# Row offsets of an adjacency list taken from accumulated squares, with the scans, the row test and two gate products rearranged

### What is the reference?

```python
agg = jnp.einsum('ij,jh,ijh->ih', adj, node_features, T)
gi = agg @ w_ih.T + b_ih
gh = node_features @ w_hh.T + b_hh
r = sigmoid(ir + hr); z = sigmoid(iz + hz)
nn_ = tanh(in_ + r * hn)
x = layernorm(x + (1 - z) * nn_ + z * x)
# then a graph attention of 4 heads over the same adjacency:
energy = where(adj > 0, leaky_relu(s_src[:, :, None] + s_dst[:, None, :]), NEG_INF)
x = layernorm(x + softmax(energy) @ h)
```

### What was edited?

Five things. (1) A row's degree is no longer the last element of its scan: ScalarE squares the tile, keeps the result in half precision as `adj16`, and the accumulated sum of squares is the degree (`tot_in[:, 0]`). The offsets come from float32 matmuls, are copied by ScalarE into `row_at`, and for tiles 1 to 3 two further products scaled by -32 are made. (2) The scans of tiles 1 to 3 begin at the row's offset, so that `positions` only multiplies by `adj16`. (3) The row one-hot of tiles 1 to 3 is no longer a clamp and a comparison on VectorE: ScalarE takes two tanh of the slots, steep and centred at the row's first and last slot, and VectorE compares them. (4) Adjacency tile 1 is loaded from ScalarE's queue, the node features second on SyncE's, and the biases later. (5) Two of the three recurrent products (`hidden`) are cut in halves and stand among the selections, `source_rows` is cut likewise, the third chunk group's source features precede the flag, and edge indices are handled chunk by chunk (ten steps for seven). The exactness of the flag's test changes to match: the sum of offsets and squares is compared with the sum of the scans' last elements. The splitting of the features into three bfloat16 parts loses its two ScalarE casts: the parts are read as the upper halves of float32 values.

```diff
-IDX = ((0,), (1,), (2, 3), (8,), (4, 5), (6, 7), (9,))
+IDX = tuple((c,) for c in ORDER)
...
 SyncE:
-            for q in range(2):
-                sp.dma_start(adj_i[:, q], adj_v[:, q]).then_inc(s_adj[q], 16)
-            sp.dma_start(x_il[:], x.rearrange("(p q) h -> p q h", q=Q)).then_inc(s_x, 16)
-            for q in range(2, Q):
-                sp.dma_start(adj_i[:, q], adj_v[:, q]).then_inc(s_adj[q], 16)
+            sp.dma_start(adj_i[:, 0], adj_v[:, 0]).then_inc(s_adj[0], 16)
+            sp.dma_start(x_il, x.rearrange("(p q) h -> p q h", q=Q)).then_inc(s_x, 16)
             sp.dma_start(whh_sb[:], w_hh.rearrange("(g p) h -> p g h", p=P)).then_inc(s_whh, 16)
+            sp.dma_start(adj_i[:, 2], adj_v[:, 2]).then_inc(s_adj[2], 16)
+            sp.dma_start(adj_i[:, 3], adj_v[:, 3]).then_inc(s_adj[3], 16)
...
 ScalarE:
+            act.dma_start(adj_i[:, 1], adj_v[:, 1]).then_inc(s_adj[1], 16)
...
-            nc.scalar.copy(x3[:, 0], x_il[:]).then_inc(s_xhi, 1)
...
             def squares(q):
                 act.wait_ge(s_adj[q], 16)
-                nc.scalar.activation(negm[:, q], adj_i[:, q], ACT.Square, accum_out=tot_in[:, 4, q:q + 1])\
+                nc.scalar.activation(adj16[:, q], adj_i[:, q], ACT.Square, accum_out=tot_in[:, 0, q:q + 1])\
                     .then_inc(s_sq, 1)
+
+            def keep_base(t):
+                act.wait_ge(s_base, t + 1)
+                n = 2 if t == 0 else 4
+                nc.scalar.copy(row_at[:, t, 0:n], base_bank[:, 4 * t:4 * t + n]).then_inc(s_basec, 1)
+
+            def slots_past(t):
+                act.wait_ge(s_mid, 1)
+                act.wait_ge(s_basec, t + 1)
+                if t == 3:
+                    act.wait_ge(s_row, 2)
+                for k in range(2):
+                    nc.scalar.activation(past[:, t % 2, k], slot_mid[:], ACT.Tanh, bias=row_at[:, t, 2 + k:3 + k], scale=32.0)\
+                        .then_inc(s_past, 1)
+            squares(0)
+            keep_base(0)
+            squares(1)
+            keep_base(1)
+            slots_past(1)
+            (copy of xT), squares(2), (bias loads), keep_base(2), squares(3), (copy of whhT),
+            slots_past(2), keep_base(3), slots_past(3), (hn_sb, a_bd, wT, wa), ...
...
 TensorE:
             def base(t):
-                pe.wait_ge(s_scan, t + 1)
+                pe.wait_ge(s_sq, t + 1)
                 if t > 0:
                     pe.wait_ge(s_basec, t)
-                deg = prefix[:, t, N - 1:N]
-                nc.tensor.matmul(base_bank[:, 0:2], upper16[:], deg.broadcast_to([P, 2]), start=True, stop=True)
-                nc.tensor.matmul(base_bank[:, 2:3], upto16[:], deg, start=True, stop=True)
-                mm = nc.tensor.matmul(base_bank[:, 3:4], ident16[:], deg, start=True, stop=True)
+                weights = (upper, upto) if t == 0 else (upper, upto, steep, steepto)
+                for k, w in enumerate(weights):
+                    mm = nc.tensor.matmul(base_bank[:, 4 * t + k:4 * t + k + 1], w[:], tot_in[:, 0, t:t + 1],
+                                          start=True, stop=True)
                 mm.then_inc(s_base, 1)
...
             base(0)
+            (four transposes of x_il into bank[5])
+            base(1)
             select(0)
             select(1)
-            (four transposes of x_il into bank[6])
-            base(1)
-            index(0), index(1)
             (three transposes of whh_sb)
+            index(0)
             select(2)
+            index(1)
+            base(2)
             select(3)
-            base(2)
             index(2)
             select(4)
+            hidden(2, bank[1], range(0, 2))
+            index(3)
+            base(3)
+            hidden(2, bank[1], range(2, 4)).then_inc(s_hnp, 1)
+            select(5)
+            index(4)
+            select(6)
+            hidden(0, bank[0], range(0, 2))
+            source_rows(0, range(2))
+            index(5)
+            source_rows(0, range(2, Q))
+            index(6)
+            hidden(0, bank[0], range(2, 4))
             (four transposes of wih_sb and wcat)
...
             source_rows(3)
             target_rows(1)
+            source_features(2)
             pe.wait_ge(s_wcc, 1)
-            hidden(2, bank[1]).then_inc(s_hnp, 1)
-            hidden(0, bank[0])
-            pe.wait_ge(s_hn, 1)
             hidden(1, bank[1])
...
 VectorE:
             def scan(t):
                 dve.wait_ge(s_adj[t], 16)
-                nc.vector.tensor_tensor_scan(prefix[:, t], ones_adj[:], adj_i[:, t], 0.0, ALU.mult, ALU.add)\
+                if t > 0:
+                    dve.wait_ge(s_basec, t + 1)
+                first = 0.0 if t == 0 else row_at[:, t, 0:1]
+                nc.vector.tensor_tensor_scan(prefix[:, t], ones_adj[:], adj_i[:, t], first, ALU.mult, ALU.add)\
                     .then_inc(s_scan, 1)
-            (keep_base and held_slots of every tile)
...
+                if t == 0:
+                    ins = nc.vector.scalar_tensor_tensor(posm[:, 0], prefix[:, 0], row_at[:, 0, 0:1], adj16[:, 0],
+                                                         ALU.add, ALU.mult)
+                else:
+                    ins = nc.vector.tensor_tensor(posm[:, t % 2], prefix[:, t], adj16[:, t], ALU.mult)
...
+                    dve.wait_ge(s_past, 2 * t)
+                    nc.vector.tensor_tensor(rows_of(t), past[:, t % 2, 0], past[:, t % 2, 1], ALU.not_equal).then_inc(s_row, 1)
```

More of the change, by code:

```diff
@@ L47, in sem @@
             return ctx.enter_context(nc.semaphore(name))
-        x_il = sb("x_il", [P, Q, H])
+        x_parts = sb("x_parts", [P, 3, Q, H])
+        x_il = x_parts[:, 0]
+        x_flat = x_parts[:, 0:1].rearrange("p a q h -> p (a q h)")
         adj_i = sb("adj_i", [P, Q, N], I32)
@@ L62, in build_gnn @@
         ident16 = sb("ident16", [P, P], F16)
-        upper16 = sb("upper16", [P, P], F16)
-        upto16 = sb("upto16", [P, P], F16)
+        upper = sb("upper", [P, P])
+        upto = sb("upto", [P, P])
+        steep = sb("steep", [P, P])
+        steepto = sb("steepto", [P, P])
         headmask = sb("headmask", [P, NH])
@@ L69, in build_gnn @@
         slot_mix = sb("slot_mix", [P, 2, 64], F16)
-        slot0 = sb("slot0", [P, CAP], F16)
+        slot_mid = sb("slot_mid", [P, CAP], F16)
         jcol = sb("jcol", [P, Q], F16)
@@ L79, in build_gnn @@
         prefix = sb("prefix", [P, Q, N], F16)
-        tot_in = sb("tot_in", [P, 5, Q])
-        margin = sb("margin", [P, 4])
-        totals = sb("totals", [P, 2 * Q])
+        tot_in = sb("tot_in", [P, 3, Q])
+        row_at = sb("row_at", [P, Q, 4])
+        adj16 = sb("adj16", [P, Q, N], F16)
+        totals = sb("totals", [P, 3 * Q])
         most = sb("most", [P, 1])
@@ L86, in build_gnn @@
         flag = sb("flag", [P, 1], I32)
-        held = sb("held", [P, 2, CAP], F16)
+        held = sb("held", [P, CAP], F16)
+        past = sb("past", [P, 2, 2, CAP], F16)
         rowhot = sb("rowhot", [P, 2 * PAIRW], F16)
@@ L92, in build_gnn @@
         edge = sb("edge", [P, NC, H])
-        x3 = sb("x3", [P, 3, Q, H], BF16)
-        xres = sb("xres", [P, Q, H])
         xr = sb("xr", [P, len(XGROUP), 4, P])
@@ L162, in upper_half @@
             return ap.bitcast(BF16)[:, 1::2]
+        x3 = upper_half(x_parts[:].rearrange("p s t h -> p (s t h)")).rearrange("p (s t h) -> p s t h", s=3, t=Q)
         u3 = upper_half(u_parts[:].rearrange("p t n k -> p (t n k)")).rearrange("p (t n k) -> p t n k", t=Q, k=3)
@@ L176, in build_gnn @@
         x_bank = [bank[4], bank[5]]
-        base_bank = bank[5][:, 0:4]
+        base_bank = bank[6]
         idx_bank = bank[7]
@@ L238, in build_gnn @@
         s_ones = sem("s_ones"); s_gap = sem("s_gap"); s_toff = sem("s_toff"); s_pad = sem("s_pad")
-        s_scan = sem("s_scan"); s_base = sem("s_base"); s_basec = sem("s_basec"); s_held = sem("s_held")
+        s_scan = sem("s_scan"); s_base = sem("s_base"); s_basec = sem("s_basec"); s_held = sem("s_held"); s_past = sem("s_past"); s_mid = sem("s_mid"); s_last = sem("s_last")
         s_pos = sem("s_pos"); s_row = sem("s_row"); s_sel = sem("s_sel"); s_col = sem("s_col")
         s_idxp = sem("s_idxp"); s_idx = sem("s_idx"); s_edge = [sem(f"s_edge{c}") for c in range(NC)]
-        s_xhi = sem("s_xhi"); s_xres = sem("s_xres"); s_xmid = sem("s_xmid"); s_xlo = sem("s_xlo")
+        s_xres = sem("s_xres"); s_xlo = sem("s_xlo")
         s_xTp = sem("s_xTp"); s_xT = sem("s_xT"); s_hhp = sem("s_hhp"); s_hhT = sem("s_hhT"); s_ihp = sem("s_ihp")
@@ L310, in _ @@
             pool.wait_ge(s_c0, 4)
-            nc.gpsimd.affine_select(out=upper16[:], in_=upper16[:], compare_op=ALU.is_ge, fill=1.0, base=0,
+            nc.gpsimd.affine_select(out=upper[:], in_=upper[:], compare_op=ALU.is_ge, fill=1.0, base=0,
                                     pattern=[[-1, P]], channel_multiplier=1).then_inc(s_ctri, 1)
@@ L316, in _ @@
                                     pattern=[[-1, P]], channel_multiplier=1).then_inc(s_cid, 1)
```

(182 more changed lines are left out.)

3 lines of the change are left out of this document (removed).

### Where does the old version spend its time?

One profiled execution on the slowest core, in us unless ns is written; L12 is line 12 of the kernel. 1 busy time (PEld: TensorE's weight loads), 2 busy tenths in 40 slices (PEclk: granted clock), 3 DMA queues, 4 the chain that ended last, 5 costly groups with the idle time before them and its releaser, 6 DMA issues.

```text
span 69.9 us, 1473 instructions
## 1 busy us (share of the span) xinstructions
PE 46.6 (67%) x545; PEld 39.3 (56%) x545; DVE 44.5 (64%) x160; ACT 16.9 (24%) x39; POOL 16.8 (24%) x30
## 2 busy tenths in 40 slices
PE   0001577465699988999998984949999848980000
PEld 0000565263499977368996764939999727860000
DVE  4547999979977647321046976775659646339950
ACT  0800332905400300603176535700300020000000
POOL 2910008418827618600000050003000000000430
PEclk9999999999999999999999999999999999999755
DMA  0758930201120111120000000000000320000022
GB/s 0 190 119 311 339 56 0 68 7 37 42 45 2 38 38 38 38 38 0 9 0 0 0 0 0 9 0 0 0 0 9 85 65 5 0 9 14 0 71 79
DMA packets 4617, 3.08 MB, mean 44 GB/s; under 512 B 2016, under 2 KB 3808, under 8 KB 4608
## 3 DMA queue, kind: packets, MB, share of 16 engines
q1 hardware_dynamic: 3488, 2.30, 11.3%
q0 software_dynamic: 320, 0.66, 4.1%
q10 hardware_dynamic: 800, 0.00, 0.6%
HBM read 2.43 MB, written 0.26 MB: 38 GB/s over the span
## 4 chain that ended last, share of the span: by engine, by line
PE 42%; DVE 35%; DMA 5%; issue 5%; ACT 4%; POOL 2%; POOLq 1%; DVEq 1%; ACTq 0%
PE bank L532 9%; DVE prefix L900 7%; PE bank L723 5%; DVE colhot L934 5%; DMA adj_i<-in_adj 5%; PE bank L779 5%; PE bank L552 4%; DVE posm L918 3%; PE bank L510 2%; PE bank L785 2%; PE bank L559 2%; PE bank L500 2%; PE bank L707 2%; DVE eprod L1079 1%; POOL rstd L355 1%
## 5 line engine op out<-in xcount | busy, mean ns | idle before, releaser
L340 POOL DMA_INDIRECT edge<-in_L_gnn_edge_table,eidx x10 | 11.2, 1119 | 14.3 <-DVE eidx L942 12.5
L532 PE MATMUL bank<-x,colhot 128*128 128x128 bf16 x120 | 9.5, 241 | 0.3 <-ACT xr L382 0.3
L532 PEld LDWEIGHTS bank<-x,colhot 128*128 128x128 f16 x120 | 8.6, 111 | 1.6 <-issue 1.2
L723 PE MATMUL bank<-h_parts,colhot 128*128 128x128 bf16 x120 | 7.6, 218 | 0.0
L723 PEld LDWEIGHTS bank<-h_parts,colhot 128*128 128x128 f16 x120 | 7.1, 96 | 0.2
L500 PE MATMUL bank<-rowhot,posm 128*128 128x128 f16 (+1 forms) x48 | 5.1, 279 | 3.0 <-DVE rowhot L923 3.0
L500 PEld LDWEIGHTS bank<-rowhot,posm 128*128 128x128 f16 x48 | 4.0, 136 | 3.5 <-DVE posm L918 1.8
L355 POOL TENSOR_TENSOR rstd<-epsv,mhalf 128x2 f32<-128x2 f32 x2 | 1.7, 828 | 18.1 <-DVE epsv L1031 18.1
L900 DVE TENSOR_TENSOR_SCAN prefix<-ones_adj,adj_i 128x512 f16<-128x512 f16 x4 | 4.9, 1221 | 1.5 <-DMA adj_i<-in_adj 1.5
L934 DVE TENSOR_TENSOR colhot<-bank,slot 128x512 f16<-128x512 f32 x8 | 5.1, 680 | 1.0 <-PE bank L500 1.0
L480 PE MATMUL bank<-prefix,upper 128*128 128x2 f16 x4 | 0.7, 187 | 7.1 <-DVE prefix L900 7.1
(11 more groups left out here) (169 smaller groups left out, 96.9 us busy)
## 6 DMA issues: line engine op xcount, KB each, us to landing
adj_i<-in_adj SPq DMA_DIRECT2D x4, 256.0 KB, 5.0
x_il<-in_x SPq DMA_DIRECT2D x1, 256.0 KB, 5.7
x1n<-x SPq DMA_DIRECT2D x4, 64.0 KB, 2.1
out<-out_sb SPq DMA_DIRECT2D x2, 128.0 KB, 1.8
whh_sb<-in_L_gnn_w_hh SPq DMA_DIRECT2D x1, 192.0 KB, 6.3
wih_sb<-in_L_gnn_w_ih SPq DMA_DIRECT2D x1, 192.0 KB, 5.8
edge<-in_L_gnn_edge_table,eidx POOLq DMA_INDIRECT x10, 2.8
wcat<-in_L_gnn_W SPq DMA_DIRECT2D x1, 64.0 KB, 6.0
```

The costliest lines, as they stand in the source:

```text
L340: nc.gpsimd.indirect_dma_start(out=edge[:, c], out_offset=None, in_=edge_table, in_offset=bass.IndirectOffsetOnAxis(ap=eidx[:, c:c + 1], a ...
L532: nc.tensor.matmul(x_bank[k % 2][:, i * P:(i + 1) * P], cols_at(jb, c), x3[:, s, jb], start=(jb == 0 and s == 0), stop=(jb == Q - 1 and s ...
L723: mm = nc.tensor.matmul(hg_at(c), cols_at(jb, c), h3[:, s, jb], start=(g == 0 and s == 0 and c % 4 == 0 and jb == 0), stop=False, skip_gro ...
```

### How fast was the old version?

| | before |
|---|---|
| time, median of 3 runs (range) | 71.67 us (71.09 to 71.68) |
| time of the profiled execution / its span | 71.68 us / 69.9 us |
| busy TensorE / weight load / VectorE | 46.6 / 39.3 / 44.5 us |
| busy ScalarE / GpSimd | 16.9 / 16.8 us |
| chain that ended last: PE / DVE / DMA | 42% / 35% / 5% |
| mean granted TensorE clock | 0.969 |

### Did it help?

The kernel now needs 4.5% more time.

| | before | after |
|---|---|---|
| time, median of 10 runs (range) | 71.72 us (71.08 to 75.5) | 74.87 us (74.03 to 79.12) |
| time of the profiled execution / its span | 71.68 / 69.9 us | 76.38 / 74.6 us |
| busy TensorE / weight load / VectorE | 46.6 / 39.3 / 44.5 us | 54.9 / 47.1 / 43.3 us |
| start of the first gate product of the sparse path | 34.41 us | 37.14 us |

The changed kernel is slower: ratio 1.0448, 95% interval 1.0384 to 1.0512, about 3.2 us.

A forecast was written before the change was run, and what follows sets the result against it. The index stage was taken as bound by VectorE's waits up to 19 us, then by a full TensorE. Gate products 1.9 + VectorE 0.6 - products and waits 1.4 = 1.1 us less: 70.5 us, range 69.0 to 72.3.

The forecast's parts named there:

- I estimate 0.25 us each, 3.5 us: Index stage, TensorE: 14 float32 offset products at 0.25 us each, 3.5 us, against about 1 us for twelve half-precision ones.
- 1.4 us lost to the products and to new waits for ScalarE: Index stage: offset products, mostly where TensorE idles but ahead of selections VectorE awaits, plus ScalarE waits, cost 1.4 us.
- The gate products: Two of three recurrent products move from TensorE's full half, after 19 us, into its idle half, saving 1.88 us.
- VectorE's part: Index stage: fewer copies and clampings, cheaper position products, more index additions; 1.7 us off VectorE, 0.6 us net.
- The strongest rival: Scans wait for square, product, copy, 0.8 us each for three; gate gain lost, 72.8 us; slower by over 1% 0.19.

### Why was the prediction wrong?

The forecast was 70.5 us with a range to 72.3, faster; measured was 74.87, slower by 4.5%.

**The main cause: 14 float32 offset products on TensorE, under-priced and put on the path.** The change replaced twelve half-precision products of the row degrees, which give each row its offset, by 14 in float32. With those 14 put back to half precision and nothing else changed, the kernel took 70.33 and 70.80 us, 1.2% faster than before (ratio 0.9784 to 0.9967) instead of 4.5% slower. In the changed kernel the path holds 6.21 us of these products; with half precision the first gate product, which ends the stage, starts 3.62 us earlier. The difference between the two numbers is what VectorE's scans and other steps, which then bound the stage, take instead.

**The step that failed first: "I estimate 0.25 us each, 3.5 us".** They measured 0.44 us each (6.21 / 14). The estimate came from a float32 product of the flag at 25.55 us, after TensorE had reached its full pace (57 ns for a matmul of 128 columns, against 107 ns earlier). For that pace it was about right. The offset products run between 6 and 20 us, at the slow pace. The fitting row stood in the same trace: the small float32 product of the attention weights ran before the pace rose and took 0.44 us of the path; in the changed kernel the same product comes after the rise and takes 0.23 us. The flag's product (timeline) and the attention weights' (chain of waits) in the kernel before, and the latter in the changed kernel:

```profile
25.55 0.37 PE L638 MATMUL bank<-tot_in,ones_f 128*128 128x8 f32 x2
...
20.91 0.44 PE bank L623 x2
...
29.56 0.23 PE bank L668 x2
```

In half precision, at the slow pace too, a whole tile's four offset products took 0.11 us of the path.

**The second step: "1.4 us lost to the products and to new waits for ScalarE".** The prediction put most of the products' added time where TensorE idles. It did say that they stand ahead of selections that VectorE waits for, so the mechanism was seen and the term was too small: the float32 products alone cost about 4 us of the kernel's time (74.87 against 70.33 and 70.80 us). TensorE did idle there before the change, 1.57 of 4.00 us in one stretch. But an engine works through its list in order, and all 14 products were on the path. In that stretch TensorE's busy time rose from 2.43 to 3.53 us and VectorE's fell from 3.53 to 2.22, with one wait of 1.73 us for a selection behind the products. VectorE's second scan sat 1.36 us waiting for the copied offset.

**The gate products: mis-sized.** The forecast took 1.88 us off the path by moving two of the three recurrent products to an earlier place, in halves. Each early half took 1.06 to 1.19 us on the path where it showed whole, as much at the slow pace as a whole product takes late (0.91 to 0.94 us). With them put back the kernel took 75.27 and 75.44 us; counted from the landing of the first tile to the first gate product the move was worth 0.52 us. With half-precision offset products it was worth nothing in that stretch (28.47 us with the move, 28.39 us without); one execution without it took 71.51 us, against 70.33 and 70.80 us with it, which is too little to show a gain.

**VectorE's part came about as forecast, and the sum kept too little of it.** The forecast took 1.7 us off VectorE's work and kept 0.6 us of it. The position product fell to 0.41 us against an estimate of 0.51. With half-precision offset products and the recurrent products back in their old place, the stage from the first tile's landing to the first gate product took 28.39 us instead of 30.02, 1.6 us less; no run separates VectorE's share of this from the rest of the change. That the 70.5 us of the forecast fit the kernel with half-precision products is a coincidence: that kernel gained these 1.6 us, nothing from the gate products in this stretch, and lost 0.66 us because the first tile landed later; the forecast had 0.6, 1.9 and 1.4 us for VectorE, the gates and the loss.

**The strongest rival named the wrong part of its mechanism.** It had each scan wait for square, product and copy on three engines, and the kernel take 72.8 us. A scan did wait, 1.36 us, but the handovers stayed when only the precision of the products changed, and the wait and the loss went. It was the length of the products, not the number of engines.

**Not in the forecast: the loads.** With the second adjacency tile on a second queue, the first landed at 5.05 to 5.72 us in the profiles, against 4.39 before. With the second tile put back on the first queue alone, VectorE's second scan started 0.52 us earlier, but the node features came later; the kernel took 73.41 to 74.45 us. A small part, not the cause.

**What stays open.** TensorE's doubling of pace came later too (below). That alone does not make the kernel slower: with half-precision offset products it also came about 1 us later than before, and that kernel was faster. What an earlier doubling would be worth was not settled: a run that gave TensorE eight more matmuls at the start kept the slow pace for the products behind them and took 74.12 and 74.23 us.

### What carries over to other kernels?

Price a small matmul from a row of the same precision and of the same part of the kernel: here the same small float32 product took 0.23 us late and 0.44 us early, and a product in half precision 0.03 us. Idle time on an engine is room only for work that nobody waits for; here work put before a release in an in-order list was on the path, however idle the engine had been. The row degrees of this data and the triangles needed no float32 product.

### What did the runs show of the hardware that was not expected?

The granted clock reads 1.00, the upper of the two levels, 2.4 GHz, from the start to 60 us in the stretches of both kernels, and yet matmuls ran at two paces. In the changed kernel six source-row matmuls (128 columns each) took 0.64 us at 27.43 us, 107 ns each, which is 1.2 columns per ns, and six took 0.34 us from 30 us on, 57 ns each. In the chain the step lies at about 28.9 us; in the kernel before it lies between 24 and 25 us, and with half-precision offsets between 25 and 26 us. Before each rise TensorE had gone from single products with waits to dense selections and source rows. So the column of the granted clock alone did not show the slow pace of the first third; the spacing of equal matmuls did.

The Trainium skill, "TensorE: Matmul & The Clock Gate", section "Wait — 56ns, not 53.3ns?", gives 106 to 107 ns a matmul of 128 columns at 1.2 GHz and 55 to 56 ns at 2.4 GHz. The traces agree closely, with 107 and 57 ns.

A recurrent product of half the columns cost as much early as a whole one late: 1.06 us for 256 columns at 25.52 us and 0.91 us for 512 at 33.17 us, both in the changed kernel.
